# Experts: two sequences in one mix and one sum, the gate weights' parts made by GpSimd, and another order on all engines

## The diff under test

One mix now takes two sequences, from both psO banks, and one sum adds two. GpSimd makes the weights in three instructions (`wfull` for the mix; a high part in two copies, rounded to float32r, and a low part), all before the turn, and VectorE's subtraction after the turn goes. On VectorE the routing of a group starts one step earlier in the list, and the statistics of the next group too; TensorE does the fourth sequence of the second layer at the start of the next step, and ScalarE does expert 4's gelu there.

```diff
+        wfull = ring("wfull", [T, GB, E])
+        wpart = ring("wpart", [T, 3, GB, E], F32R)
...
             def all_weights(g, r):
                 ge(pool, b_prod, 4 * (g - 1))
+                pool.wait_ge(b_hmul, g + 1)
+                pool.tensor_tensor(wfull[r][:], hmul[r][:], hot2[r][:], ALU.add).then_inc(b_w, 1)
+
+            def weights_high(g, r):
+
                 ge(pool, bpe_wT, g - 1)
                 pool.wait_ge(b_hmul, g + 1)
-                pool.tensor_tensor(wfull[r][:], hmul[r][:].unsqueeze(1).broadcast_to([T, 3, GB, E]),
-                                   hot2[r][:].unsqueeze(1).broadcast_to([T, 3, GB, E]), ALU.add).then_inc(b_w, 1)
+                pool.tensor_tensor(wpart[r][:, 0:3:2], hmul[r][:].unsqueeze(1).broadcast_to([T, 2, GB, E]),
+                                   hot2[r][:].unsqueeze(1).broadcast_to([T, 2, GB, E]), ALU.add).then_inc(b_whigh, 1)
+
+            def weights_rest(g, r):
+                pool.wait_ge(b_w, g + 1)
+                pool.wait_ge(b_whigh, g + 1)
+                pool.tensor_tensor(wpart[r][:, 1], wfull[r][:], wpart[r][:, 0].bitcast(F32), ALU.subtract).then_inc(b_wlow, 1)
...
             # GpSimd, expert_step
                 if live(k):
-                    add_epsilon(k, par)
                     inverse_deviation(k, par)
                 if live(k - 2):
                     half_gap(k - 2, par)
+                    hot_difference(k - 2, par)
                     first_weight(k - 2, par)
-                    hot_difference(k - 2, par)
                     spread_weight(k - 2, par)
...
                     all_weights(k - 2, par)
+                    weights_high(k - 2, par)
+                    weights_rest(k - 2, par)
+                if live(k + 1):
+                    add_epsilon(k + 1, opp)
...
             # TensorE
             def turn_weights(g, r):
-                pe.wait_ge(b_w, g + 1)
+                pe.wait_ge(b_wlow, g + 1)
...
-                pe.transpose(Wb[0:3 * GB * E, 256:256 + T], wfull[r][:], ident[:]).then_inc(bpe_wT, 1)
+                pe.transpose(Wb[0:3 * GB * E, 256:256 + T], wpart[r][:].bitcast(F32), ident[:]).then_inc(bpe_wT, 1)
...
             def expert_step(k, par):
                 opp = 1 - par
+                if live(k - 3):
+                    weigh_biases(k - 3, opp)
+                if live(k - 4):
+                    second_layer(k - 4, 3, par)
                 if live(k - 2):
                     first_layer(k - 2, 0, par)
                     first_layer(k - 2, 1, par)
+                if live(k - 1):
+                    turn_x(k - 1, opp)
                 if live(k - 3):
-                    weigh_biases(k - 3, opp)
                     second_layer(k - 3, 0, opp)
                     second_layer(k - 3, 1, opp)
                 if live(k - 1):
-                    turn_x(k - 1, opp)
+                    logits(k - 1, opp)
                 if live(k - 2):
                     first_layer(k - 2, 2, par)
                     first_layer(k - 2, 3, par)
-                if live(k - 1):
-                    logits(k - 1, opp)
-                if live(k - 2):
                     turn_weights(k - 2, par)
                 if live(k - 3):
                     second_layer(k - 3, 2, opp)
-                    second_layer(k - 3, 3, opp)
...
             # ScalarE, expert_step: the order after the change
+                    activate(k - 3, 4, opp)
                     activate(k - 3, 5, opp)
                     take_weights(k - 3, opp)
                     activate(k - 3, 6, opp)
...
                     activate(k - 2, 0, par)
                     activate(k - 2, 1, par)
-                    activate(k - 2, 2, par)
                     squash_gap(k - 2, par)
-                    activate(k - 2, 3, par)
                 if live(k - 1):
                     take_x(k - 1, opp)
+                if live(k - 2):
+                    activate(k - 2, 2, par)
+                if live(k - 1):
                     take_x_high(k - 1, opp)
                 if live(k - 2):
-                    activate(k - 2, 4, par)
+                    activate(k - 2, 3, par)
...
             # VectorE
+            def mix(g, m, r):
+
+                first = 2 * m
+                dve.wait_ge(bpe_y, 4 * g + first + 2)
                 dve.wait_ge(b_w, g + 1)
-                dve.tensor_tensor(prod[r][:, b, :, 0:E], Y[q][:].rearrange("p (c e) -> p c e", e=E),
-                                  wfull[r][:, 0, b, :].unsqueeze(1).broadcast_to([T, C, E]), ALU.mult).then_inc(b_prod, 1)
+                dve.tensor_tensor(prod[r][:, first:first + 2, :, 0:E], heads_out[:].rearrange("p q (c e) -> p q c e", e=E),
+                                  wfull[r][:, first:first + 2, :].unsqueeze(2).broadcast_to([T, 2, C, E]), ALU.mult).then_inc(b_prod, 2)
+
+            def mix_sum(g, m, r):
...
+                dve.wait_ge(b_prod, 4 * g + first + 2)
+                dve.tensor_reduce(yout[r][:, first:first + 2, :], prod[r][:, first:first + 2], AX.X, ALU.add).then_inc(b_final, 2)
...
-            def weights_low(g, r):
-
-                mid = slice(GB * E, 2 * GB * E)
-                dve.wait_ge(b_wT, g + 1)
-                dve.tensor_tensor(wT[r][mid], Wb[mid, 256:256 + T], wT[r][mid].bitcast(F32), ALU.subtract).then_inc(b_wlow, 1)
```

More of the change, by code:

```diff
@@ L179, in build_program @@
         hmul = ring("hmul", [T, GB, E])
-        wfull = ring("wfull", [T, 3, GB, E])
+        wfull = ring("wfull", [T, GB, E])
+        wpart = ring("wpart", [T, 3, GB, E], F32R)
         wT = ring("wT", [3 * GB * E, T], F32R)
@@ L227, in build_program @@
         s_heads2 = sem("a_heads2")
-        b_whalf, b_wlow, s_b2_part = sem("b_whalf"), sem("b_wlow"), sem("b2_part")
+        b_whalf, b_whigh, b_wlow, s_b2_part = (sem(n) for n in ("b_whalf", "b_whigh", "b_wlow", "b2_part"))
         s_store = [sem("store_a"), sem("store_b")]
@@ L659, in turn_weights @@
             def turn_weights(g, r):
-                pe.wait_ge(b_w, g + 1)
+                pe.wait_ge(b_wlow, g + 1)
                 ge(pe, b_xhi, g + 2 if live(g + 1) else 0)
-                pe.transpose(Wb[0:3 * GB * E, 256:256 + T], wfull[r][:], ident[:]).then_inc(bpe_wT, 1)
+                pe.transpose(Wb[0:3 * GB * E, 256:256 + T], wpart[r][:].bitcast(F32), ident[:]).then_inc(bpe_wT, 1)
             def weigh_biases(g, r):
-                pe.wait_ge(b_wlow, g + 1)
+                pe.wait_ge(b_wT, g + 1)
                 pe.matmul(Wb[:, 0:GB * C], wT[r][:], b2_part[:], start=True, stop=True).then_inc(bpe_yb, 1)
@@ L993, in route_hot2 @@
                 dve.tensor_tensor(hot2[r][:], rank[r][:], bcast(best[r], E), ALU.is_equal).then_inc(b_hot2, 1)
-            def mix(g, b, r):
-                s, q = 4 * g + b, b % 2
-                dve.wait_ge(bpe_y, s + 1)
+            def mix(g, m, r):
+                first = 2 * m
+                dve.wait_ge(bpe_y, 4 * g + first + 2)
                 dve.wait_ge(b_w, g + 1)
-                dve.tensor_tensor(prod[r][:, b, :, 0:E], Y[q][:].rearrange("p (c e) -> p c e", e=E),
-                                  wfull[r][:, 0, b, :].unsqueeze(1).broadcast_to([T, C, E]), ALU.mult).then_inc(b_prod, 1)
-            def mix_sum(g, b, r):
-                s = 4 * g + b
-                if b == 0:
+                dve.tensor_tensor(prod[r][:, first:first + 2, :, 0:E], heads_out[:].rearrange("p q (c e) -> p q c e", e=E),
+                                  wfull[r][:, first:first + 2, :].unsqueeze(2).broadcast_to([T, 2, C, E]), ALU.mult).then_inc(b_prod, 2)
+            def mix_sum(g, m, r):
+                first = 2 * m
+                if m == 0:
                     dve.wait_ge(b_base, g + 1)
                     ge(dve, s_store[r], 8 * (g - r))
-                dve.wait_ge(b_prod, s + 1)
-                dve.tensor_reduce(yout[r][:, b, :], prod[r][:, b], AX.X, ALU.add).then_inc(b_final, 1)
+                dve.wait_ge(b_prod, 4 * g + first + 2)
+                dve.tensor_reduce(yout[r][:, first:first + 2, :], prod[r][:, first:first + 2], AX.X, ALU.add).then_inc(b_final, 2)
             def ln_ready(g):
@@ L1173, in expert_step @@
                 opp = 1 - par
+                if live(k - 2):
+                    route_rank(k - 2, par)
+                    route_best(k - 2, par)
+                    route_hot(k - 2, par)
                 if live(k - 4):
                     mix_sum(k - 4, 0, par)
[L1176 to L1202, removed]
                 if live(k - 2):
                     route_rest(k - 2, par)
[L1205 to L1208, removed]
                 if live(k - 3):
@@ L1211, in expert_step @@
                 if live(k - 2):
+                    route_top2(k - 2, par)
+                if live(k - 4):
+                    mix(k - 4, 1, par)
+                if live(k - 2):
                     route_equal2(k - 2, par)
-                if live(k - 4):
-                    mix_sum(k - 4, 3, par)
-                if live(k - 2):
                     route_rank2(k - 2, par)
```

(18 more changed lines are left out.)

## The computation

```python
xn = (x - mu) * rsqrt(var + EPS) * gamma + beta
logits = einsum('bsd,de->bse', xn, Wr) + br
top_vals, top_idx = top_k(logits, 2)
w = softmax(top_vals)
w_full = einsum('bsk,bske->bse', w, one_hot(top_idx, E))
for e in range(E):                      # E = 8, hidden 128, out 64
    h = gelu(xn @ W1[e] + b1[e])
    y += (h @ W2[e] + b2[e]) * w_full[..., e, None]
h = h + y
```

## Baseline

| | |
|---|---|
| time, median of 3 | 680.1 us (680.08 to 681.16) |
| the profiled execution, its time / span | 679.95 us / 678.2 us |
| granted TensorE clock, mean over the span | 0.991 |
| PE busy | 634.5 us (94%) |
| DVE busy | 586.9 us (87%) |
| ACT busy | 546.4 us (81%) |
| POOL busy | 262.9 us (39%) |
| 450 to 550 us (experts): PE, DVE, ACT, POOL busy | 99.45, 98.82, 90.38, 36.16 us of 100 |
| 650 to 678 us (end of the experts): PE, DVE, ACT busy | 22.21, 24.09, 14.03 us of 28 |

### Profiler output for the unedited kernel

The page is one execution under the profiler, slowest core; times in us unless marked ns, Lnnn a source line. Parts: engine busy times, 40 slices in busy tenths (PEclk is TensorE's granted clock), DMA queues, the critical chain, the costliest instruction groups (busy, mean ns, idle before and its releaser), DMA issues.

```text
span 678.2 us, 28492 instructions
## 1 busy us (share of the span) xinstructions
PE 634.5 (94%) x9441; PEld 490.7 (72%) x9441; DVE 586.9 (87%) x2113; ACT 546.4 (81%) x1347; POOL 262.9 (39%) x539
## 2 busy tenths in 40 slices
PE   4599999999999999999998699999999999999996
PEld 3367776777777777777775478887788778887785
DVE  3678888888888888888885499999999999999998
ACT  0078888887888888888888798899988898899882
POOL 2436344343443435444364433333333333333310
PEclk9999999999999999999999699999999999999999
DMA  5211111111111111111000000000000000000001
GB/s 129 71 51 47 41 45 36 49 46 40 43 39 48 40 44 45 39 46 37 27 2 1 2 10 18 12 11 15 15 15 15 15 15 15 8 15 15 18 18 25
DMA packets 45539, 20.79 MB, mean 31 GB/s; under 512 B 40739, under 2 KB 41379, under 8 KB 45507
## 3 DMA queue, kind: packets, MB, share of 16 engines
q1 hardware_dynamic: 40626, 19.12, 10.9%
q10 hardware_dynamic: 4832, 1.12, 0.8%
q0 software_dynamic: 48, 0.13, 0.1%
HBM read 16.06 MB, written 4.29 MB: 30 GB/s over the span
## 4 chain that ended last, share of the span: by engine, by line
PE 59%; issue 17%; ACT 8%; DVE 8%; POOL 4%; DMA 1%; SPq 1%; DVEq 1%; POOLq 1%; ACTq 0%
PE psT L505 11%; PE psO L655 9%; PE psS L496 9%; ACT prob L737 7%; PE psO L518 6%; PE psM L587 5%; PE psM L597 5%; PE psS L644 4%; PE psT L644 3%; PE psM L557 2%; PE psM L530 1%; PE psM L543 1%; DVE prod L1057 1%; POOL wfull L411 1%; PE psM L668 1%
## 5 line engine op out<-in xcount | busy, mean ns | idle before, releaser
L737 ACT ACTIVATE prob<-psS,nmax 128x128 f32<-128x128 f32 x512 | 145.0, 391 | 1.5 <-DVE nmax L919 1.4
L655 PE MATMUL psO<-w_sb,hT 128*64 128x64 f32 x4096 | 133.5, 224 | 0.7 <-DVE prod L1000 0.7
L655 PEld LDWEIGHTS psO<-w_sb,hT 128*64 128x64 f32 x4096 | 124.6, 138 | 8.7 <-DVE prod L1000 0.8
L745 ACT COPY probT<-psT 128x512 f32<-128x512 f32 x128 | 79.4, 621 | 44.5 <-PE psT L505 44.5
L919 DVE TENSOR_REDUCE nmax<-psS 128x4 f32<-128x512 f32 x128 | 84.7, 683 | 17.7 <-PE psS L496 17.6
L505 PE MATMUL psT<-ident,prob 128*128 128x128 f32 x512 | 84.3, 287 | 9.7 <-ACT prob L737 9.3
L1010 DVE TENSOR_REDUCE yout<-prod 128x64 f32<-128x576 f32 x128 | 92.5, 743 | 0.0
L1000 DVE TENSOR_TENSOR prod<-psO,wfull 128x512 f32<-128x512 f32 x128 | 87.7, 687 | 1.9 <-PE psO L655 0.8
L820 ACT ACTIVATE hT<-psS,b_sb 128x512 f32<-128x512 f32 x128 | 80.6, 686 | 5.0 <-PE psS L644 5.0
L820 ACT ACTIVATE hT<-psT,b_sb 128x512 f32<-128x512 f32 x128 | 84.3, 687 | 0.0
L518 PE MATMUL psO<-u,probT 128*64 128x65 f32 x2048 | 80.6, 227 | 2.1 <-DVE onorm L929 0.7
(11 more groups left out here) (141 smaller groups left out, 1217.4 us busy)
## 6 DMA issues: line engine op xcount, KB each, us to landing
ids<-x_ids SPq DMA_DIRECT2D x32, 256.0 KB, 3.2
pe_rows<-table SPq DMA_DIRECT2D x128, 48.0 KB, 1.8
out<-yout SPq DMA_DIRECT2D x32, 128.0 KB, 1.9
qkv<-w_qkv ACTq DMA_DIRECT2D x2, 192.0 KB, 4.4
w_f<-w ACTq DMA_DIRECT2D x2, 128.0 KB
w_sb<-w ACTq DMA_DIRECT2D x1, 256.0 KB
b_diag<-b ACTq DMA_DIRECT2D x12, 2.0 KB
table<-emb_tab SPq DMA_DIRECT2D x1, 96.0 KB, 4.7
```

The source lines that it names most:

```text
L655: last = pe.matmul(Y[b % 2][t:t + 64].rearrange("p (c e) -> p e c", e=E)[:, e, :], hT[r][:, e, tok + t:tok + t + 64], w2_sb[:, e, :], star ...
L737: last = act.activation(prob[q][:, 2 * p + r, :], S[r][:, (2 * q + p) * T:(2 * q + p + 1) * T], ACT.Exp, bias=nmax[r][:, q, p:p + 1])
L745: act.copy(probT[q][:], PT[q][:].rearrange("p (h i) -> p h i", h=HEADS)).then_inc(s_pt, 1)
```

## A guess before measuring

The prediction took TensorE to set the expert loop's pace, with waits for GpSimd's weights added. From 680.1 us it took 3.0 for those waits and 1.0 for the drain: 676.1 us, between 672.0 and 681.5.

## Timing with the edit

New time over old: 1.0141, so slower.

The changed kernel takes 690.7 us (689.85 to 691.18) against 680.1 us: a ratio of 1.0141, 95% interval 1.0124 to 1.0158. It is slower by 10.6 us, where 4 us less was forecast. All ratios here compare executions at a mean granted clock of 0.98 or more; one execution, of the changed kernel with shortened sums, took 858.6 us at a clock of 0.66 and is in none of the ratios.

The account below looks back on a forecast made before the run.

Parts of the forecast that it names:

- TensorE sets the pace: Expert loop: TensorE runs 8.86 us between weight turns without a wait, 9.13 when the turn waits for GpSimd's `wfull`.
- TensorE's own work is the same: Expert loop: TensorE's work stays unchanged, so most of VectorE's saving becomes VectorE idle time.
- VectorE then needs about 8.3 us a group: VectorE, expert loop: fewer mixes, sums and no subtraction save perhaps 0.6 us a group, putting it under TensorE's 8.86.
- The wait for the weights goes, 3.0 us: Turn of the weights on TensorE: earlier hot2 removes 11 waits for `wfull` of 0.27 us each, 3.0 us.
- The drain gives about 1 us: After the last group, where VectorE has the long end: about 1 us less.
- The handover at zero, with 1 to 2 us either way: Handover from attention, with other tile-shape switches on TensorE: no change, 1 to 2 us either way.
- The strongest way to the other side: Second layer waits for the two-bank mix: TensorE stalls 0.3 us in 28 groups, 8.4 us, about 685 us; slower overall 0.19.

Follow-up runs that it names:

- its five variants: The changed kernel with: short sums (686.4 us); fourth sequence back (690.5 us); VectorE reordered (692.1 us); single mixes and sums (685.0 us); those plus fourth sequence back (689.6 us).

## Looking back

### Why the prediction was wrong

The forecast was 676.1 us (672.0 to 681.5), faster by 4 us; measured was 690.7 us, slower by 10.6.

The main cause is that the new orders lengthened the serial lists of both engines that bound the expert loop, though the work in them was the same or less. TensorE's own list (its fixed sequence of operations, without waits) went from 8.82 to 9.06 us a step, seen when VectorE was relieved by sums over fewer experts in each kernel. VectorE's list went from 8.98 to 9.16 us on average, and that is what the steps take: from 420 to 650 us VectorE stands for no other engine in either kernel. Over 29 steps this is +5.3 us. Another 2.7 us were lost at the end, and 2.6 us before the second step.

- **"TensorE sets the pace."** This failed. TensorE hardly waited, but its own list was 8.82 us in a step of 8.98. With sums over fewer experts, which take 0.95 us a group from VectorE, the kernel before fell from 681.6 to 675.2 us on the same chip and its mean step to 8.82. The wait for the gate weights, read as a local fault worth 3.0 us, was how VectorE's pace reached it.
- **"TensorE's own work is the same."** True of the matmuls, false of the time; the switches between tile shapes had been put at zero. Cutting the second layer from two blocks to three and parting the logits from the turn of the weights added two changes of tile shape, and the list grew by 0.24 us a step, 0.14 of it where a block of 64 matmuls became two of 32 and 0.10 at the logits and the turn. That the changes of shape themselves take this time is argued, not shown. The growth alone puts TensorE's new list 0.08 us over the old step: even a free VectorE could not have made the steady loop faster.
- **"VectorE then needs about 8.3 us a group."** The size of the saving was right: the mixes, sums and the subtraction gave the forecast 0.6 us a step back between starts (mixes 2.42 to 2.26, sums 2.64 to 2.52, subtraction 0.31). In records the forecast had it at 0.86; its own terms, four times 0.15 and 0.283, make 0.88. The term left out is the 14 small routing operations with their gaps and the loop's jump: 1.7 us a step before, 2.5 after. In the old order most stood behind a long independent operation and took 0.10 us. In the new one they stand together, 0.2 to 0.3 us each where one needs the one in front, and the jump falls behind small operations too. Another order on VectorE with the pairs kept didn't help (692.1 us, ratio 1.0148, steps of 9.06 and 9.36 us in turn). Four mixes and four sums of one sequence each again, nearly every small operation behind a long one and all else as in the changed kernel, did: every steady step took 9.06 us, and the kernel 685.0 us, ratio 1.0053.
- **"The wait for the weights goes, 3.0 us."** It went (its row gave 2.6 us; the 3.0 came from the difference between two steps), and 24 waits of the second layer for the mix of two sequences took its place, 7.0 us in all on TensorE's weight loads. Since VectorE paced both kernels, neither wait was the price.
- **"The drain gives about 1 us."** The drain took 2.7 us more. One mix reads both psO banks, so TensorE and VectorE work by turns there, with waits of 1.47 and 1.37 us; with mixes of one sequence this part took 12.4 us again, as before the change, not 15.1.
- **"The handover at zero, with 1 to 2 us either way."** It was +2.6 us to the second turn of the weights. The trace shows VectorE standing 5.8 us for the first group's logits, which the new list asks for one step earlier, ahead of the last attention group's division; TensorE then waits 1.64 us for that division. It also shows the granted clock at 0.50 (1.2 GHz) from 390 to 395 us, after TensorE had been busy for 3.83 of the 5 us in front, where the kernel before had 1.00, after 4.34 of 5; from 375 to 385 us both had been at about half (0.62 and 0.50 before, 0.50 after). The lines after:

```profile
378.01 0.20 DVE L957 TENSOR_TENSOR lg<-psM,br_bc 128x32 f32<-128x32 f32 x1 [5.79 <-PE psM L557]
...
380.54 2.00 PE L532 MATMUL psO<-u,probT 128*64 128x65 f32 x32 [1.64 <-DVE onorm L946]
...
390.00:395.00 5.00, 4.31 (x17) 2.50 (x16) 2.67 (x16) 3.99 (x10) 1.51 (x4) 0.50 0.00 0
```

  No run isolated this part, and it scatters: the kernel before with sums over fewer experts, with the same handover, came to its second turn at 398.8 us, 1.6 later than the kernel before, and the changed kernel and its five variants came to theirs at 398.1 to 401.7. So what share of the 2.6 us is the change's own stays open.
- **"The strongest way to the other side", a stall at the mix of two sequences, because VectorE's small operations run 0.6 us longer, 685 us.** It came nearly in that form: they ran 0.8 us longer, and TensorE's step was 0.26 us longer in every second step, not 0.3 in each. Slower had been given a chance of 0.19, and TensorE's longer list and the loss at the end, which were the rest, weren't in it.

### What to carry to other kernels

When two engines are both nearly full, find each one's own list by relieving the other (shorten one operation and leave the order); a wait that the profile shows may only be how the slower list reaches the faster one. The busy share doesn't tell which one is slower: VectorE set the pace of the changed kernel at 93.5% busy, TensorE stood at 99.0%. Merging two long instructions saves its fixed part, here 0.08 us for a mix, but it also takes away a place behind which a small dependent operation or the loop's jump costs little, here worth 0.1 to 0.5 us, and it ties buffers that were free separately. On TensorE count the changes of tile shape in a step before cutting a block in two; that they are what made its list longer here is argued, not shown.

### What the runs showed of the hardware that was not expected

- On VectorE, small operations (128x32) start 0.10 to 0.12 us apart where one doesn't need the other, and 0.2 to 0.32 us apart where it waits for the one in front. The Trainium skill, "VectorE: DVE Perf Modes", The DRAIN you can't avoid, states for a row of eight copies that a semaphore after each costs nothing extra. Here, for operations this small, waiting for the one in front costs 0.1 to 0.2 us each, and the measurement decides.
- The Trainium skill, "VectorE: DVE Perf Modes", Rules for kernel authors, advises to lower the number of operations in chained work. Here the kernel with four long instructions a group more (685.0 us, ratio 1.0053) was faster than the changed kernel (690.7 us, ratio 1.0141), as the gaps of the small ones were what had to be hidden.
- The loop's jump on VectorE cost 0.08 us behind a mix of one sequence, 0.12 behind a sum of one sequence, 0.30 behind the four `moments` and 0.55 behind a single small operation. What in the jump takes the time is open.
- TensorE's list grew with the number of its changes of tile shape: seven a step 8.82 us, eight 8.90 (the changed kernel with the second layer's fourth sequence back behind the third), nine 9.06. The operations stood in another order too, so this is a correlation.
